# One core, a fused tower: gathers by kind within a token group, eight attention units ahead of the second group's chain, shorter spacing of the third and fourth groups' steps

## The edit

- In each group GpSimd issues the 16 geo gathers first and then the 8 embedding gathers, each kind with its own semaphore. The geo rows have three buffers instead of two; group 1's lies in R3.
- TensorE turns and projects group 0's geo rows when these have arrived, then turns the later stage's weights, then the features. ScalarE copies the turned weights inside group 0's chain.
- Attention starts when group 0's features are there. Units 0 to 7, which read group 0 alone, run ahead of group 1's chain; group 1's geo rows are turned and projected at units 2 to 6. At unit 8 each engine runs the rest of group 1's chain whole, and TensorE then starts again with the scores of units 8, 9 and 10 (`lead`).
- The chains of groups 2 and 3 start at units 9 and 34, and their steps are closer: the last one is step 22, not 25.

```diff
-        geo_raw = [x[:, 0:NP * GEO].rearrange("p (t c) -> p t c", t=NP) for x in (R2, R1[:, T + T // 2:])]
+        geo_raw = [x[:, 0:n * GEO].rearrange("p (t c) -> p t c", t=n)
+                   for x, n in ((R2, GT), (R3[:, 7168:], GT), (R1[:, T + T // 2:], NP))]
+
+        def geo_of(t):
+
+            g = min(t // GT, 2)
+            return geo_raw[g][:, t - g * GT, :]
...
-        CHAINS = {2: 5, 3: 30}
+        CHAINS = {1: 2, 2: 9, 3: 34}
...
         def tokens_act(act, g):
             ts, s = slice(*GROUPS[g]), st[0]
-            for i in range(ts.start // 4, ts.stop // 4):
-                geo_act(act, i)
-
             act.wait_ge(sem("glogit_ready"), g + 1)
             act.activation(gate[:, ts], glogit[:, ts], ACT.Exp, scale=-1.0).then_inc(sem("gate_exp"), 1)
 
             act.activation(act_warm[:, 1:2], act_warm[:, 0:1], ACT.Sqrt)
+            if g == 0:
+                for i in range(4):
+                    n = min(BANK, 14 * P + 40 - i * BANK)
+                    act.wait_ge(sem("wT_done"), i + 1)
+                    act.activation(WT[:, i * BANK:i * BANK + n], ps[:, i, 0:n], ACT.Copy).then_inc(sem("WT_ready"), 1)
             act.wait_ge(sem("ln_centred"), g + 1)
             act.activation(sq[:, ts, :], xc[:, ts, :], ACT.Square).then_inc(sem("ln_squared"), 1)
 
             act.wait_ge(sem("ln_var"), g + 1)
             act.activation(s[:, 5:8:2, ts], s[:, 4:8:2, ts], ACT.Sqrt).then_inc(sem("ln_root"), 1)
+            act.activation(act_warm[:, 1:2], act_warm[:, 0:1], ACT.Exp)
...
             dve.wait_ge(sem("geo_taken"), ts.stop // 4)
-            for i in range(ts.start // GT, ts.stop // GT):
-                dve.wait_ge(sem(f"gathered{i}"), 16 * 3 * GT)
+            dve.wait_ge(sem(f"emb_in{g}"), 16 * GT)
...
         def tokens_dve(dve, ch, g):
             for i in range(2 * g, 2 * g + 2):
-                taken_dve(dve, i, 6 + i % 2)
+                taken_dve(dve, i, (2 if g else 6) + i % 2)
...
-        def tokens_pe(pe, g):
-
-            t0, t1 = GROUPS[g]
-            if g:
-                pe.wait_ge(sem("fT_out0"), fg_range(g)[0] - fg_range(g)[0] // 2)
-                pe.wait_ge(sem("fT_out1"), fg_range(g)[0] // 2)
-            first = t0 // 4
-            for i in range(first, t1 // 4 + 1):
-                if i < t1 // 4:
-                    if i % (GT // 4) == 0:
-                        pe.wait_ge(sem(f"gathered{4 * i // GT}"), 16 * 3 * GT)
-                    if i >= first + 2:
-                        pe.wait_ge(sem("geoT_ready"), i - 1)
-                    for k in range(4):
-                        t = 4 * i + k
-                        last = pe.transpose(ps[0:GEO, 4 + i % 2, k * P:(k + 1) * P], geo_raw[t // NP][:, t % NP, :],
-                                            ident[:, :])
-                    last.then_inc(sem("geo_transposed"), 1)
-                if i > first:
-
-                    pe.wait_ge(sem("geoT_ready"), i)
-                    if i >= first + 3:
-                        pe.wait_ge(sem("geo_taken"), i - 2)
-                    for k in range(4):
-                        last = pe.matmul(ps[:, 6 + (i - 1) % 2, k * C:(k + 1) * C],
-                                         geoT[:, (i - 1) % 2, k * P:(k + 1) * P], wprojT[:, :], start=True, stop=True)
-                    last.then_inc(sem("geo_projected"), 1)
+        def first_geo_pe(pe):
+
+            pe.wait_ge(sem("geo_in0"), 16 * 2 * GT)
+            for i in range(2):
+                for t in range(4 * i, 4 * i + 4):
+                    last = pe.transpose(ps[0:GEO, 4 + i, t % 4 * P:(t % 4 + 1) * P], geo_of(t), ident[:, :])
+                last.then_inc(sem("geo_transposed"), 1)
+            for i in range(2):
+                pe.wait_ge(sem("geoT_ready"), i + 1)
+                for k in range(4):
+                    last = pe.matmul(ps[:, 6 + i, k * C:(k + 1) * C], geoT[:, i, k * P:(k + 1) * P], wprojT[:, :],
+                                     start=True, stop=True)
+                last.then_inc(sem("geo_projected"), 1)
+
+        def feats_pe(pe, g):
+
             pe.wait_ge(sem("f_split"), g + 1)
             pe.wait_ge(sem("f_doubled"), 2 * g + 2)
-            pe.wait_ge(sem("geo_taken"), t1 // 4)
-            if g == 0:
-                pe.wait_ge(sem("ident_ready"), 2)
+            pe.wait_ge(sem("geo_taken"), 2 * g + 2)
+            pe.wait_ge(sem("ident_ready"), 2)
             for i in range(*fg_range(g)):
-                if i >= 4 + fg_range(g)[0]:
-                    pe.wait_ge(sem(f"fT_out{i % 2}"), (i - 4) // 2 + 1)
                 m, q = FG[i]
                 bank = ps[:, 4 + i % 4, :].bitcast(F16)
...
                 if step in (0, 1):
                     i = 2 * g + step
                     if step == 0:
-                        pe.wait_ge(sem(f"gathered{g}"), 16 * 3 * GT)
+                        pe.wait_ge(sem(f"geo_in{g}"), 16 * 2 * GT)
                     pe.wait_ge(sem("geoT_ready"), 2 * g)
                     pe.wait_ge(sem(f"fT_out{step}"), (3 * g + 1 - step) // 2)
                     for k in range(4):
                         t = 4 * i + k
-                        last = pe.transpose(ps[0:GEO, 2 + step, k * P:(k + 1) * P], geo_raw[t // NP][:, t % NP, :],
+                        last = pe.transpose(ps[0:GEO, 2 + step, k * P:(k + 1) * P], geo_of(t),
                                             ident[:, :])
                     last.then_inc(sem("geo_transposed"), 1)
-                elif step in (3, 4):
-                    pe.wait_ge(sem("geoT_ready"), 2 * g + step - 2)
+                elif step in (2, 3) and g > 1 or step in (3, 4) and g == 1:
+                    k0 = step - (2 if g > 1 else 3)
+                    pe.wait_ge(sem("geoT_ready"), 2 * g + k0 + 1)
                     for k in range(4):
-                        last = pe.matmul(ps[:, step - 1, k * C:(k + 1) * C], geoT[:, step - 3, k * P:(k + 1) * P],
+                        last = pe.matmul(ps[:, 2 + k0, k * C:(k + 1) * C], geoT[:, k0, k * P:(k + 1) * P],
                                          wprojT[:, :], start=True, stop=True)
                     last.then_inc(sem("geo_projected"), 1)
-                elif step in (18, 19, 21):
-                    m = (18, 19, 21).index(step)
+                elif step in (15, 16, 18) and g > 1:
+                    m = (15, 16, 18).index(step)
...
-                elif step == 10:
+                elif step == 9 and g > 1:
                     act.wait_ge(sem("glogit_ready"), g + 1)
                     act.activation(gate[:, ts], glogit[:, ts], ACT.Exp, scale=-1.0).then_inc(sem("gate_exp"), 1)
-                elif step == 13:
+                elif step == 12 and g > 1:
                     act.wait_ge(sem("ln_centred"), g + 1)
                     act.activation(sq[:, ts, :], xc[:, ts, :], ACT.Square).then_inc(sem("ln_squared"), 1)
-                elif step == 16:
+                elif step == 14 and g > 1:
                     act.wait_ge(sem("ln_var"), g + 1)
                     act.activation(s[:, 5:8:2, ts], s[:, 4:8:2, ts], ACT.Sqrt).then_inc(sem("ln_root"), 1)
-                elif step == 20:
+                elif step == 17 and g > 1:
                     act.wait_ge(sem("f_ready"), g + 1)
                     act.activation(F4[:, ts, 0:C], fn[:, ts, :], ACT.Copy, scale=FSCALE).then_inc(sem("f_doubled"), 1)
-                elif step == 21:
+                elif step == 18 and g > 1:
                     act.wait_ge(sem("f_split"), g + 1)
                     act.activation(F4[:, ts, 3 * C:], F_lo[:, ts, :], ACT.Copy).then_inc(sem("f_doubled"), 1)
-                elif step in (22, 23, 25):
-                    m = (22, 23, 25).index(step)
+                elif step in (19, 20, 22) and g > 1:
+                    m = (19, 20, 22).index(step)
...
+                if g == 1:
+                    continue
+                if step in (5, 6):
+                    taken_dve(dve, 2 * g + step - 5, step - 3)
+                if step == 6:
                     gate_products(dve, ch, g)
-                elif step == 8:
+                elif step == 7:
                     gate_logits(dve, ch, g)
+                elif step == 9:
+                    gate_dve(dve, ch, g)
                 elif step == 10:
-                    gate_dve(dve, ch, g)
-                elif step == 11:
                     centre_dve(dve, ch, g)
+                elif step == 12:
+                    spread_dve(dve, ch, g)
                 elif step == 14:
-                    spread_dve(dve, ch, g)
-                elif step == 17:
                     norms_dve(dve, ch, g)
-                elif step == 18:
+                elif step == 15:
                     feats_dve(dve, ch, g)
-                elif step in (21, 22, 24):
-                    m = (21, 22, 24).index(step)
+                elif step in (18, 19, 21):
+                    m = (18, 19, 21).index(step)
...
         def attention_act(act):
-            for g in range(2):
```

(85 more changed lines are left out.)

## The computation

```python
def tok(item_ids, emb_table, fourier_table, visit_table, w_proj, w_gate, b_gate):
    ids = clip(item_ids, 0, max_id)
    item_emb = emb_table[ids]                                  # 64
    geo = concat([fourier_table[ids], visit_table[ids]], -1)   # 64 + 24 = 88
    geo_delta = einsum('bsf,df->bsd', geo, w_proj) * (item_ids != 0)
    gate_logit = einsum('bsf,of->bso', concat([item_emb, geo_delta], -1), w_gate) + b_gate
    gate = 0.2 * sigmoid(gate_logit) * (item_ids != 0)
    return item_emb + gate * geo_delta

def attn(feats):
    f = l2norm(feats.reshape(B * N, C))      # 4096 x 64
    a = softmax(f @ f.T, axis=-1)            # 4096 x 4096
    return l2norm(f * 0.8 + (a @ f) * 0.2)

h = tok(x, ...)
h = h + attn(layernorm(h))
...                                          # three more stages, untouched
```

## Baseline

| what | before |
|---|---|
| time, median of 3 (lowest to highest) | 939.87 us (939.24 to 943.65) |
| the profiled execution: its time, its span | 938.4 us, 936.2 us |
| busy share of the span: PE, DVE, ACT, POOL | 75%, 80%, 59%, 33% |
| granted TensorE clock, mean | 0.894 |
| granted clock by fortieth of the span, the first six | 0.9, 0.9, 0.8, 0.5, 0.9, 0.9 |
| idle time of DVE before L325 (evictions of the projection) | 52.0 us |

### Profiler output for the unedited kernel

How to read it: one execution, slowest core, us unless ns; L and a number is a source line. 1 busy time by engine, 2 the same in 40 slices (tenths; PEclk the granted TensorE clock), 3 DMA queues, 4 the chain that set the end, 5 groups by cost and what they waited for, 6 DMA issues and landing times.

```text
span 936.2 us, 12168 instructions
## 1 busy us (share of the span) xinstructions
PE 701.5 (75%) x3757; PEld 411.8 (44%) x3757; DVE 750.0 (80%) x1188; ACT 554.5 (59%) x1259; POOL 306.3 (33%) x319
## 2 busy tenths in 40 slices
PE   0223989889999982799999999999276050396998
PEld 0222534444444451566666666766145020243443
DVE  0135899899898888599999999999676899966797
ACT  0034888788888851687887877877232286155200
POOL 7777870000000001234554554554105424330000
PEclk9985999999999995899999999999675575587999
DMA  2232110000000001000000000000000000000000
GB/s 23 22 20 24 17 15 1 1 1 1 1 0 1 0 1 45 1 1 1 0 0 0 0 0 0 0 1 1 1 0 1 0 0 0 0 1 1 1 22 22
DMA packets 18341, 5.37 MB, mean 6 GB/s; under 512 B 16352, under 2 KB 17280, under 8 KB 18304
## 3 DMA queue, kind: packets, MB, share of 16 engines
q0 software_dynamic: 3072, 2.50, 3.1%
q1 hardware_dynamic: 15232, 2.41, 1.4%
HBM read 3.84 MB, written 1.05 MB: 5 GB/s over the span
## 4 chain that ended last, share of the span: by engine, by line
PE 54%; DVE 24%; issue 7%; POOL 7%; ACT 7%; DVEq 0%; DMA 0%; ACTq 0%; POOLq 0%
PE ps L710 9%; PE ps L1542 5%; POOL R L2160 5%; PE ps L702 5%; PE ps L703 5%; PE ps L953 4%; PE ps L974 4%; PE ps L929 3%; PE ps L994 3%; DVE R L640 2%; PE ps L955 2%; PE ps L1402 2%; ACT R L1086 2%; PE ps L1397 2%; PE ps L1019 1%
## 5 line engine op out<-in xcount | busy, mean ns | idle before, releaser
L640 DVE TENSOR_TENSOR R<-R 128x1024 f16<-128x1024 f32 x128 | 156.0, 1225 | 23.5 <-ACT R L600 20.9
L1086 ACT ACTIVATE R<-ps,R 128x128 f32<-128x128 f32 x512 | 146.7, 381 | 13.5 <-PE ps L974 8.6
L710 PE MATMUL ps<-R,F 128*128 128x512 f16 x512 | 131.3, 379 | 4.6 <-DVE R L640 4.5
L600 ACT ACTIVATE R<-ps 128x1024 f32<-128x1024 f32 x128 | 129.9, 1022 | 1.9 <-PE ps L703 1.4
L702 PE MATMUL ps<-R 128*128 128x512 f16 x256 | 97.1, 379 | 5.6 <-ACT R L600 4.7
L703 PE MATMUL ps<-R 128*128 128x512 f16 x256 | 97.0, 379 | 0.0
L1170 DVE COPY R<-ps 128x512 f32<-128x512 f32 x128 | 87.6, 685 | 7.1 <-PE ps L974 6.2
L953 PE MATMUL ps<-KZ,qs 128*128 128x512 f32 x256 | 92.8, 445 | 0.1
L1160 DVE TENSOR_REDUCE R<-ps 128x4 f32<-128x512 f32 x128 | 87.2, 682 | 6.4 <-PE ps L955 5.6
L974 PE MATMUL ps<-ident,R 128*128 128x128 f32 x512 | 77.5, 274 | 7.1 <-DVE R L1170 7.1
L599 ACT ACTIVATE R<-ps 128x1024 f16<-128x1024 f32 x64 | 65.5, 1023 | 25.2 <-PE ps L703 24.7
(11 more groups left out here) (356 smaller groups left out, 1494.7 us busy)
## 6 DMA issues: line engine op xcount, KB each, us to landing
out_dram<-h SPq DMA_DIRECT2D x3, 256.0 KB, 2.3
R<-L_tok_fourier_table_dram,idx POOLq DMA_INDIRECT x32, 3.2
R<-in_L_ffn_wq_dram SPq DMA_DIRECT2D x32, 1.0 KB
R<-n_L_tok_visit_table_dram,idx POOLq DMA_INDIRECT x32, 2.9
R<-in_L_tok_emb_table_dram,idx POOLq DMA_INDIRECT x32, 3.3
F<-in_L_ffn_Wd_dram SPq DMA_DIRECT2D x2, 256.0 KB
R<-in_L_ffn_fc_w_dram SPq DMA_DIRECT2D x16, 1.0 KB
cols<-in_L_ffn_fc_b_dram SPq DMA_DIRECT2D x16, 0.1 KB
```

The source lines that it names most:

```text
L600: act.activation(e32[:, u, :].rearrange("p (b n) -> p b n", b=2), s_in, ACT.Exp, scale=1.0 / FSCALE ** 2, accum_out=racc[:, bass.ds(j, 1), ...
L640: dve.tensor_tensor(el[:, u, :], e32[:, u, :], eh[:, u, :], ALU.subtract).then_inc(sem("e_split"), 1)
L710: pe.matmul(ps[:, ACC[k] + c, :], F4[:, bass.ds(j, 1), C:3 * C].rearrange("p t c -> p (t c)"), part[:, u, c * BANK:(c + 1) * BANK], start= ...
L1086: last = act.activation(Pb[:, e, g * P:(g + 1) * P], ps[:, e, g * P:(g + 1) * P], ACT.Exp, bias=negmax[:, e, g:g + 1])
```

## Forecast, written ahead of the run

Gathers and two dependent chains bound the front, then TensorE's pace. Eight units (13.8 us) plus about 1 us leave the path, 1 us is taken back: 939.9 - 14 = 926 us, 8 times in 10 between 919 and 933.

## On the chip

Change in run time: -1.6%.

The changed kernel takes 925.29 us (median of 4, 923.76 to 928.84), the kernel before beside it 941.76 us (median of 4, 939.24 to 944.11). The ratio is 0.984 (95% interval 0.981 to 0.987), so it is faster by 1.3 to 1.9%. The profiled execution took 923.8 us with a span of 921.7 us.

The account below looks back on a forecast made before the run.

Parts of the forecast that it names:

- What bounds the front: Up to the first scores: bound by the gathers and two chains depending on them; then attention at TensorE's pace, 1.73 us a unit.
- eight units of attention: Units 0 to 7 fill a stretch with TensorE nearly idle, ending near 72 us; 13.8 us leave the path.
- The order of the gathers: Group 0's front: geo rows first hide turning and projecting behind embedding gathers; gate products start near 37.2 us, 5.9 us earlier.
- The gathers of group 1: Before group 1's gate products: busy engines move the landing from 68 to about 71 us, still in time.
- First and second start of scores: Start of attention near 54.5 us; scores after group 1's chain near 90 instead of 91.1, about 1 us gained.
- The rival that said slower: half clock: Units 0 to 7 and second start: clock stays at 0.52, the 14 us gain goes, about 945 us; slower 0.03.
- 1 us taken back for the closer steps: Later chains: same VectorE work on fewer units, and group 2's last copy one unit nearer its use; costs 1 us.

## Afterwards

### Why the prediction was right, and where a step missed

**What bounds the front.** The prediction took the front for a chain of gathers and two dependent chains, with attention behind it at 1.73 us a unit. The traces after say the same: the second unit's weighing follows the first one's by 1.73 us, and with group 1's chain put whole ahead of all units, its gate products start at 68.1 us, right when the last embedding row lands.

**The main cause: eight units of attention run while the kernel had waited for group 1's gathers and chain.** TensorE was busy 0.30 us of the 7 us from 61 to 68 us before, and 7.00 us of them after. The start of the remaining 120 units stayed where the start of all 128 had been, 90.8 us against 91.1; the first eight units of before had taken 13.7 us (first to ninth unit's exponentials, 93.1 to 106.8 us), and the end of attention came 13.0 us earlier (last exponentials at 324.2 us instead of 337.1). With the eight units moved back behind group 1's chain, the end of attention came only 4.1 us earlier than before and the time was 933.8 us, with 943.5 us for the kernel before beside it: the units carry the larger share, 8.8 us of the 13.0. It is not the full 13.8 us that the prediction gave eight units of 1.73 us, as the units also hold up group 1's chain: without them its gate products start at 68.1 us and the scores at 85.1, with them at 73.8 and 90.8, so 5.7 us go back.

**The order of the gathers carries the rest.** The prediction said group 0's gate products would start 5.9 us earlier, at 37.2. They started at 37.8, 5.3 us earlier, as the last embedding row came at 37.75. With the old order of gathers, the separate semaphores and the units kept, they started at 41.4: 1.7 of the 5.3 us come from the semaphores and 3.6 us from the order. In that kernel the end of attention came 7.9 us earlier than before and the time was 934.0 us (943.5 us before beside it): the order is worth 5.0 us. Taken away one at a time they make 8.8 and 5.0 us, put in one at a time 4.1 (the order) and 7.9 us (the units); the whole is 13.0, so the two are nearly independent, and neither alone is the gain. In its profiled execution each kernel with one half of the change taken away also lost about 1.4 us to a spell of half clock at 189 or 194 us, which the whole change did not have, so neither share is exact to better than that. The shares rest on one trace each, read to the end of attention; the times, 933.8 and 934.0 us, show that both halves are needed, but not which is the larger.

**The gathers of group 1.** The prediction had them stretched by the busy engines, to 71 us, still in time. The last one was issued at 66.4 us, against 64.9 before; with the 3.5 us from issue to landing of the last one in the kernel with group 1's chain ahead of all units, that makes a landing near 70 us (an estimate), and VectorE did not wait for it. Right.

**First and second start of scores.** Predicted near 54.5 and 90, measured 55.1 and 90.8. From gate products to first scores the two chains took 17.2 and 17.0 us, with 17.0 predicted. So the second start came 0.3 us ahead of the only start of before, and not about 1 us: the eight units ended later than forecast, and group 1's gate products, forecast for 73, started at 73.8 us.

**The rival that said slower: half clock.** The prediction named the granted clock as what could undo the gain, at 945 us. It did act, but took far less than the 14 us feared. At the second start the clock stood at half (score matmuls 0.43 us apart instead of 0.22, granted clock 0.50 from 87 to 90.8 us and 0.56 from there to 97 us). With TensorE kept busy by matmuls of zeros meanwhile, the clock stayed at full speed and the end of attention came 2.7 us earlier: 1.3 us on the transposes of group 1's features and 1.5 us behind them. The 1.3 us were also in the kernel before, whose transposes took 2.72 us. The 1.5 us are not what such a pause must cost: with the gathers in the old order TensorE idled as long, 12.75 us, ahead of the same transposes, which took 2.72 us too, and the scores behind them were 0.22 us apart. The units 0 to 7 ran at half clock only for their first eight matmuls, not all along. The Trainium skill, "TensorE: Matmul & The Clock Gate", Part 1, says that the throttled state is the default and activity releases the throttle; the run with TensorE kept busy agrees, with 1.00 granted from 73 to 97 us.

**The step that missed: 1 us taken back for the closer steps.** It rested on the thought that the same VectorE work on fewer units must hurt. With the old spacing put back in the fourth group's chain alone, the part that holds this chain, from the 31st to the 65th unit's exponentials, took 73.25 us instead of 71.10. The closer steps gain 2.15 us there; the weighing waited for VectorE 4.6 us in total with the old spacing and 2.6 us with the new. What the prediction gave no price is the later start: the kernel before, with the old spacing and this chain started four units earlier, took 70.08 us. That is 3.2 us less than with the old spacing and the later start, though no run moved the start alone.

The sum held all the same, by luck. The 120 units after the second start took 233.4 us, against 246.0 us for the 128 of before, 12.6 us less, where the first eight of before had taken 13.7. The 1.0 us between the two has the size of what the prediction took back, and is made of other things: 1.5 us more by the half clock at the second start, 1.0 us more in the fourth group's part (71.10 against 70.08), and 1.5 us less in the third group's part (from the 9th to the 31st unit's exponentials 48.17 us with TensorE kept busy, 49.63 before). Why the third group's part became shorter is not shown. With the 0.3 us of the earlier start the terms make the 13.0 us.

**The number.** Predicted 926, measured 925.3; that it is so near is luck. The forecast took 14 us off 939.9; the kernel before measured 941.8 us beside the changed one, so the medians differ by 16.5 us, the profiled executions by 14.6 us in time, and the ends of attention by 13.0 us. The stages behind attention, the same program in all runs, varied by up to 5.8 us between profiled executions. So the times don't test the terms of the sum; the traces do, up to the end of attention.

### What to carry to other kernels

When two dependent chains stand ahead of a long loop and the second one waits for its data, look for loop iterations that need the first chain alone and run them in that wait. Here eight units worth 13.7 us did so; they ended after the data had landed, held the second chain back by 5.7 us, and were still worth 8.8 us. Count data by kind, with a semaphore each, so that a step waits for what it reads; a semaphore of its own alone let the geo rows be turned 1.7 us sooner, even with the old order. And a pause of the matmul engine can have a price of its own, here 2.7 us for a pause of 12.8 us, which matmuls of zeros took away. When steps are moved, price the place where a chain starts and not only the spacing of its steps.

### What the runs showed of the hardware beyond the expected

- The half clock can come in the middle of attention too. At the same place of the program, with the same 2.25 us wait of TensorE for ScalarE, two kernels fell to half clock for about 3.4 us (at 189.3 and 194.1 us) and lost 1.4 us; the changed kernel did not. TensorE had been busy for 8.57 of the 13 us from 176 to 189 us in the first of them, and for 8.92 of the 13.8 us ahead of the same matmuls in the changed kernel, all at a granted clock of 1.00. Kernels that differ only ahead of that place can thus differ by 1.4 us behind it.
- The first scores met the clock at either level: at 55.1 us the matmuls were 0.43 us apart in the changed kernel, and 0.22 us apart at the same place of the program in the kernel with the old spacing of the fourth chain, whose attention so gained 0.8 us by the first exponentials (57.1 us instead of 57.9). Nothing in the code ahead of that place differs. Which level the first matmuls meet is thus not fixed by the program alone. At the second start both levels came too, though there the order of the gathers differs: scores 0.43 us apart at 90.8 us in the changed kernel, 0.22 us apart at 94.6 us in the one with the old order. The two levels are the ones that the Trainium skill, "TensorE: Matmul & The Clock Gate", Part 1, gives as 1.2 and 2.4 GHz.
